# Local attention: eight scaled turns of the probabilities by TensorE, with diagonal matrices made on VectorE

## What was changed

Before, VectorE scales each half of the heads (r = 0, 1) of a tile's unnormalised probabilities by the reciprocal of the row sums, and TensorE turns the four 128x128 blocks of each half by transposes. After, VectorE takes one reciprocal of all eight row sums and builds, for each head, two 64x64 diagonal matrices (one for each window) of these reciprocals; TensorE multiplies the unscaled probabilities by the diagonals, which turns and scales them in one. These are 16 matmuls of 64 rows by 128 columns against 64x64, all ahead of the scores, and the results are laid out by window in place of by half. The orders change too: VectorE rotates k of tile t after `h_low` of t+1 in place of one slot earlier, GpSimd computes the inverse norms first in its slot, the second half of the row maxima and exponentials comes first, and the inverse norms `rr` get two buffers.

```diff
@@ GpSimd
                 def inverse_norms(t):
                     G = l * TILES + t
                     pool.wait_ge(S["ss_ok"], G + 1)
-                    if G:
-                        pool.wait_ge(S["q_ok"], G)
-                    pool.tensor_tensor(rr[:], ss[:, t % 2, :], half_neg[:], ALU.pow).then_inc(S["rr_ok"], 1)
+                    if G >= 2:
+                        pool.wait_ge(S["q_ok"], G - 1)
+                        pool.wait_ge(S["k_ok"], G - 1)
+                    pool.tensor_tensor(rr[:, t % 2, :], ss[:, t % 2, :], half_neg[:], ALU.pow).then_inc(S["rr_ok"], 1)
...
                 for t in range(TILES + 1):
-                    if t >= 1:
-                        q_added(t - 1)
                     if t < TILES:
+                        inverse_norms(t)
+                        q_added(t)
                         k_added(t)
-                        inverse_norms(t)
                         k_normed(t)
@@ ScalarE
                 def exps(t, r):
                     G, u = l * TILES + t, t % 2
-                    act.wait_ge(S["mx_ok"], 2 * G + r + 1)
+                    act.wait_ge(S["mx_ok"], 2 * G + 2 - r)
...
-                def pt_evac(t, r):
-                    act.wait_ge(S["pt_ps"], 2 * (l * TILES + t) + r + 1)
-                    A(wpT[:, r].rearrange("p g c -> p (g c)"), bank(turned[r]), ACT.Copy).then_inc(S["pt_ok"], 1)
+                def pt_evac(t, win):
+                    act.wait_ge(S["pt_ps"], l * TILES + t + 1)
+                    A(wpT[:, win], bank(turned[win]), ACT.Copy).then_inc(S["pt_ok"], 1)
...
                     if here(t - 2):
+                        pt_evac(t - 2, 1)
                         pt_evac(t - 2, 0)
                     if here(t):
                         k_evac(t)
-                    if here(t - 2):
-                        pt_evac(t - 2, 1)
                     if here(t - 1):
-                        exps(t - 1, 0)
+                        exps(t - 1, 1)
                     if here(t + 2) and l + t + 2:
                         h_evac(t + 2)
                     if here(t - 1):
-                        exps(t - 1, 1)
+                        exps(t - 1, 0)
                     if here(t):
+                        v_evac(t, t % 4)
                         q_evac(t)
                     if here(t + 2):
                         square(t + 2, 1)
-                    if here(t):
-                        v_evac(t, t % 4)
-                    if here(t + 2):
                         square(t + 2, 0)
@@ VectorE
-                def probs_norm(t, r):
-
-                    G, c, u = l * TILES + t, slice(4 * r, 4 * r + 4), t % 2
-                    dve.wait_ge(S["probs"], 2 * G + r + 1)
-                    wrinv = bank(3 + r, 4)
-                    V.reciprocal(wrinv, wrowsum[:, u, c]).then_inc(S["rinv_ok"], 1)
-                    dve.wait_ge(S["rinv_ok"], 2 * G + r + 1)
-                    V.tensor_tensor(wprob[:, r], wprob[:, r], wrinv.unsqueeze(2).broadcast_to([P, 4, P]), ALU.mult).then_inc(S["pn_ok"], 1)
+                def probs_diag(t):
+
+                    G, u = l * TILES + t, t % 2
+                    dve.wait_ge(S["probs"], 2 * G + 2)
+                    wrinv = bank(3, HEADS)
+                    V.reciprocal(wrinv, wrowsum[:, u, :]).then_inc(S["rinv_ok"], 1)
+                    if G:
+                        dve.wait_ge(S["pt_ps"], G)
+                    dve.wait_ge(S["rinv_ok"], G + 1)
+                    V.tensor_tensor(diag, ident64[:].unsqueeze(1).broadcast_to([P, HEADS, WINDOW]),
+                                    wrinv.unsqueeze(2).broadcast_to([P, HEADS, WINDOW]), ALU.mult).then_inc(S["dg_ok"], 1)
...
                     if here(t + 1) and l + t + 1:
                         h_low(t + 1)
+                    if here(t):
+                        rotate(t, 1)
                     if here(t - 2):
-                        probs_norm(t - 2, 0)
-                        probs_norm(t - 2, 1)
+                        probs_diag(t - 2)
                     if t == TILES:
                         group_low(0)
+                    if here(t):
+                        q_normed(t)
                     if here(t + 1):
-                        rotate(t + 1, 1)
                         sumsq(t + 1)
                     if here(t - 1):
+                        rowmax(t - 1, 1)
                         rowmax(t - 1, 0)
-                    if here(t):
-                        q_normed(t)
-                    if here(t - 1):
-                        rowmax(t - 1, 1)
                     if here(t - 3):
                         residual(t - 3)
@@ TensorE
-                def turn_probs(t, r):
+                def turn_probs(t):
                     G = l * TILES + t
-                    pe.wait_ge(S["pn_ok"], 2 * G + r + 1)
+                    pe.wait_ge(S["dg_ok"], G + 1)
                     if t + 1 < TILES:
-                        pe.wait_ge(S["v_ok" if r else "q_t"], G + 2)
-                    elif r:
-                        pe.wait_ge(S["v_ok"], G + 1)
-                    for g in range(HEADS // 2):
-                        last = tr(bank(turned[r], P, g * P), wprob[:, r, g, :], ident[:])
+                        pe.wait_ge(S["q_t"], G + 2)
+                        pe.wait_ge(S["v_ok"], G + 2)
+                    for i in range(HEADS):
+                        for win in range(2):
+                            rows = slice(win * WINDOW, (win + 1) * WINDOW)
+                            last = mm(bank(turned[win], WINDOW, i * WINDOW), wprob[rows, i // 4, i % 4, :], diag[rows, i, :],
+                                      start=True, stop=True)
                     last.then_inc(S["pt_ps"], 1)
...
                     if here(t - 1):
-                        turn_probs(t - 1, 0)
+                        turn_probs(t - 1)
                     if t == TILES - 1:
                         turn_h(0, 0)
                     if here(t):
                         wscores(t)
                     if here(t + 1):
                         turn_k(t + 1)
-                    if here(t - 1):
-                        turn_probs(t - 1, 1)
```

More of the change, by code:

```diff
@@ L56, in build_program @@
         identb = sb("identb", [P, P], bf16)
+        ident64 = sb("ident64", [P, WINDOW])
         causal = sb("causal", [P, P], bf16)
@@ L124, in build_program @@
         wkT = part(HEADS // 2, 2 * P)
-        part(BANK)
+        diag = part(2 * HEADS // 2, WINDOW)
         wv = part(4, INNER)
@@ L128, in build_program @@
         wprob = part(2, 4, P)
-        wpT = part(2, 4, P)
+        wpT = part(2, INNER)
         oT = part(HEADS // 2, P)
@@ L132, in build_program @@
         sums = sb("sums", [P, 2 * HEADS, 2])
-        rr = sb("rr", [P, 2 * HEADS])
+        rr = sb("rr", [P, 2, 2 * HEADS])
         q_nrm = part(INNER)
@@ L178, in build_program @@
             h_ld1 xt_ps h_hi h_t wa_hi wa_lo wf_hi wf_lo tab_ok q_ps k_ps v_ps q_sq k_sq ss_sum ss_ok rr_ok q_ok
-            q_rot k_rot q_sum k_sum k_ok q_t k_t sc_ps mx_ok probs pt_ps pt_ok rinv_ok pn_ok v_ok vs_hi0 vs_hi1 vs_lo0
+            q_rot k_rot q_sum k_sum k_ok q_t k_t sc_ps mx_ok probs pt_ps pt_ok rinv_ok dg_ok v_ok vs_hi0 vs_hi1 vs_lo0
             vs_lo1 o_ps ot_ok wo_ps q_turned k_turned hc_ld0 hc_ld1 c_step c_mv c_part c_rs c_hn c_t_ps c_hT c_hi c_lo
@@ L464, in k_normed @@
                     pool.tensor_tensor(k_rot.rearrange("p (h d) -> p h d", d=DH), rsum[:, INNER:].rearrange("p (h d) -> p h d", d=DH),
-                                       rr[:, HEADS:].unsqueeze(2).broadcast_to([P, HEADS, DH]), ALU.mult).then_inc(S["k_ok"], 1)
+                                       rr[:, t % 2, HEADS:].unsqueeze(2).broadcast_to([P, HEADS, DH]), ALU.mult).then_inc(S["k_ok"], 1)
                 for t in range(TILES + 1):
-                    if t >= 1:
-                        q_added(t - 1)
                     if t < TILES:
+                        inverse_norms(t)
+                        q_added(t)
                         k_added(t)
-                        inverse_norms(t)
                         k_normed(t)
@@ L741, in _ @@
             dve.wait_ge(S["iota0"], 4)
+            for lo in (0, WINDOW):
+                V.tensor_copy(ident64[lo:lo + WINDOW], ident[lo:lo + WINDOW, lo:lo + WINDOW])
             V.tensor_copy(identb[:], ident[:]).then_inc(S["zeroed"], 1)
@@ L977, in q_normed @@
                     V.tensor_tensor(q_nrm.rearrange("p (h d) -> p h d", d=DH), rsum[:, 0:INNER].rearrange("p (h d) -> p h d", d=DH),
-                                    rr[:, 0:HEADS].unsqueeze(2).broadcast_to([P, HEADS, DH]), ALU.mult).then_inc(S["q_ok"], 1)
+                                    rr[:, t % 2, 0:HEADS].unsqueeze(2).broadcast_to([P, HEADS, DH]), ALU.mult).then_inc(S["q_ok"], 1)
                 def rowmax(t, r):
@@ L1253, in qkv @@
                     elif t >= 2:
-                        pe.wait_ge(S["pt_ok"], 2 * (G - 1))
+                        pe.wait_ge(S["pt_ok"], 2 * (G - 2) + 1)
                     elif t:
```

(6 more changed lines are left out.)

## The program it belongs to

```python
def local_attention(q, k, v):
    b, h, n, d = q.shape
    w = n // WINDOW                                   # WINDOW = 64
    bq = q.reshape(b, h, w, WINDOW, d) * QK_SCALE
    ...
    bk, bv = (look_around(bk), look_around(bv))       # previous window, own window: 128 keys
    ...
    sim = jnp.einsum('bhwid,bhwjd->bhwij', bq, bk)
    ...
    sim = jnp.where(mask, -jnp.finfo(sim.dtype).max, sim)
    attn = jax.nn.softmax(sim, axis=-1)
    out = jnp.einsum('bhwij,bhwjd->bhwid', attn, bv)
    return out.reshape(b, h, n, d)

def _layer(x, wqkv, qs, ksc, wo, ...):
    h = shift_token(x)
    q, k, v = jnp.split(h @ wqkv, 3, axis=-1)         # then to heads
    q = l2norm(q) * qs
    k = l2norm(k) * ksc
    q, k = rotary_xpos(q, k)
    x = x + local_attention(q, k, v) @ wo             # heads put together
    ...                                               # shift, layer norm, gated MLP
```

## Where the time went without the edit

| what | value |
|---|---|
| time, median of 3 runs (lowest to highest) | 1535.65 us (1535.3 to 1537.12) |
| the profiled execution: its own time, its span | 1537.7 us, 1535.9 us |
| busy share of the span: PE, DVE, ACT, POOL | 94%, 87%, 80%, 67% |
| stretch 400 to 700 us (local attention): PE, DVE, ACT, POOL busy | 296.55, 291.34, 278.12, 252.82 us of 300 |
| granted TensorE clock in that stretch | 1.00 |
| one tile there: first k pass (L1151) of a tile to that of the next | 499.80 to 507.44 us: 7.64 us |
| chain that ended last, shares of the span | DVE 40%, PE 37%, issue 14%, ACT 7% |

### Its profile

The page is one execution under the profiler, slowest core; times in us unless marked ns, Lnnn a source line. Parts: engine busy times, 40 slices in busy tenths (PEclk is TensorE's granted clock), DMA queues, the critical chain, the costliest instruction groups (busy, mean ns, idle before and its releaser), DMA issues.

```text
span 1535.9 us, 44429 instructions
## 1 busy us (share of the span) xinstructions
PE 1450.4 (94%) x15904; PEld 1185.6 (77%) x15904; DVE 1331.2 (87%) x3283; ACT 1223.6 (80%) x3857; POOL 1021.5 (67%) x1013
## 2 busy tenths in 40 slices
PE   5999996999999999999889979999999999998997
PEld 3777774778888888888778857888888888876886
DVE  4787777999999999999767779999999999995776
ACT  3667664889999999999744448999999999996886
POOL 4334345888888888888422167888888888882555
PEclk9999998999999999999999989999999999999999
DMA  5100000111221222221111202221221221211132
GB/s 163 27 1 1 1 5 6 41 44 45 45 46 45 46 46 59 45 45 43 36 35 36 56 20 58 45 45 45 45 45 45 58 46 45 45 42 32 45 74 69
DMA packets 125817, 66.09 MB, mean 43 GB/s; under 512 B 89460, under 2 KB 108832, under 8 KB 125600
## 3 DMA queue, kind: packets, MB, share of 16 engines
q1 hardware_dynamic: 125600, 63.24, 17.8%
HBM read 8.92 MB, written 4.19 MB: 9 GB/s over the span
## 4 chain that ended last, share of the span: by engine, by line
DVE 40%; PE 37%; issue 14%; ACT 7%; POOL 1%; ACTq 0%; POOLq 0%; DVEq 0%
DVE wnegmax L982 11%; DVE sums L956 10%; DVE region L966 10%; PE PS L1151 7%; ACT region L598 5%; PE PS L1219 5%; PE PS L1153 5%; PE PS L1152 4%; PE PS L1408 4%; PE PS L1189 4%; DVE region L977 4%; PE PS L1204 2%; PE PS L1172 2%; DVE hT_lo L948 2%; DVE ys L1000 2%
## 5 line engine op out<-in xcount | busy, mean ns | idle before, releaser
L456 POOL TENSOR_TENSOR rr<-ss,half_neg 128x16 f32<-128x16 f32 x128 | 372.6, 2911 | 142.5 <-DVE region L977 142.3
L615 ACT ACTIVATE region<-PS,wnegmax 128x128 f32<-128x128 f32 x1024 | 366.2, 392 | 1.1 <-DVE wnegmax L982 1.1
L434 POOL TENSOR_TENSOR region<-region 128x512 f32<-128x512 f32 x256 | 323.0, 1281 | 28.9 <-DVE region L966 28.8
L966 DVE TENSOR_TENSOR region<-PS,tab 128x1024 f32<-128x1024 f32 x256 | 312.3, 1220 | 26.2 <-ACT region L598 12.3
L615 ACT ACTIVATION_READ_ACCUMULATOR region<-PS,wnegmax 128x1 f32 x1024 | 238.0, 232 | 0.0
L1151 PE MATMUL PS<-w_qkv_hi,hT_hi 128*128 128x512 f32 x384 | 178.3, 464 | 28.4 <-DVE hT_lo L948 17.0
L598 ACT ACTIVATE region<-PS 128x512 f32<-128x512 f32 x256 | 153.9, 602 | 49.5 <-PE PS L1153 49.2
L993 DVE TENSOR_TENSOR region<-region,PS 128x512 f32<-128x512 f32 x256 | 176.0, 688 | 8.8
L982 DVE TENSOR_REDUCE wnegmax<-PS 128x4 f32<-128x512 f32 x256 | 174.4, 682 | 3.8 <-PE PS L1328 3.8
L1288 PE MATMUL PS<-ident,region 128*128 128x128 f32 x1024 | 154.4, 273 | 6.8 <-DVE region L993 5.0
L630 ACT ACTIVATE region<-PS 128x512 f32<-128x512 f32 x256 | 156.2, 611 | 5.2 <-PE PS L1288 5.2
(11 more groups left out here) (137 smaller groups left out, 3252.6 us busy)
## 6 DMA issues: line engine op xcount, KB each, us to landing
region<-region SPq DMA_DIRECT2D x254, 128.0 KB, 2.3
xs<-in_L_attn_x SPq DMA_DIRECT2D x8, 512.0 KB, 4.0
region<-ys SPq DMA_DIRECT2D x128, 32.0 KB, 1.7
region<-ys SPq DMA_DIRECT2D x32, 128.0 KB
out<-ys SPq DMA_DIRECT2D x16, 256.0 KB, 2.4
region<-ys SPq DMA_DIRECT2D x128, 28.0 KB, 1.8
region<-ys SPq DMA_DIRECT2D x32, 112.0 KB
region<-ys SPq DMA_DIRECT2D x128, 3.8 KB, 2.0
```

The lines of the kernel that those rows point to most:

```text
L434: return pool.tensor_tensor(halves(rsum[:, s * INNER:(s + 1) * INNER]), halves(terms[:, s, 0, :]), halves(terms[:, s, 1, :])[:, :, ::-1, : ...
L456: pool.tensor_tensor(rr[:], ss[:, t % 2, :], half_neg[:], ALU.pow).then_inc(S["rr_ok"], 1)
L615: last = A(wprob[:, r, g, :], bank(3 + r, P, g * P), ACT.Exp, bias=wnegmax[:, h:h + 1], accum_out=wrowsum[:, u, 4 * r + g:4 * r + g + 1])
L966: V.tensor_tensor(terms[:, s].rearrange("p a (h d) -> p a h d", d=DH), bank(s).rearrange("p (h d) -> p h d", d=DH).unsqueeze(1).broadcast_ ...
```

## On the chip

New time over old: 1.1361, so slower.

The changed kernel takes 1745.68 us (median of 4 runs, 1743.76 to 1747.1) against 1536.26 us for the kernel before (median of 4 runs, one more than above): a ratio of 1.1361 (95% interval 1.1347 to 1.1375), 209 us slower. The profiled execution has a span of 1742.0 us, against 1535.9.

A forecast was written before the change was run, and what follows sets the result against it. The prediction took a loop through TensorE, ScalarE and VectorE to bound each tile: 4.48 + 1.75 + 0.30 + 0.28 + 1.23 = 8.04 us, 0.40 above 7.64. Over 128 tiles that adds 51 us: 1587 us, range 1528 to 1640.

The forecast's parts named there:

- it gets slower: Whole kernel: 1587 us forecast, with chances of 0.75 for slower, 0.05 for the same and 0.2 for faster.
- the saving on VectorE: VectorE loses one of two 0.69 us scalings and a small reciprocal: some 0.85 us a tile if alone.
- the rotation of k enters the loop: The k product must wait for VectorE's rotation of the tile before, behind the input's low part: 1.23 us more.
- The turn, taken as 1.15 us: TensorE's 32 instructions of 64 columns, sized by the values' row: 1.15 us in place of 0.60 ahead of scores.
- The forecast loop: One tile's way through TensorE, ScalarE and VectorE: 8.04 us, 0.40 above 7.64, 51 us over 128 tiles.
- The rest of the loop: Stations besides the turn: to the input's copy 1.75 us, copy 0.30, low part 0.28, rotation of k 1.23.
- a copy that moved: One copy that now comes earlier: 0.60 us taken off 2.35, leaving 1.75 us between ScalarE's two copies.
- the loop closes through ScalarE: ScalarE's exponentials and the rotation close the loop; if not, TensorE alone bounds the tile, about 7.5 us, 1518 us.
- TensorE's work stays near 7.6 us: TensorE's own work a tile, with no room for a saving: near 7.6 us at best.
- The one way past 1640 us: If the 64-row matmuls of the two windows do not overlap, the turn takes up to twice as long.

## Afterwards

### Why the prediction was wrong

The loss has two causes. The main one is TensorE's own work: the turn of the probabilities grew from 0.96 to 1.93 us a tile, because it now loads weights 32 times in place of 8, 128 columns each time. The second one is idle time: TensorE now waits in every tile, with the k product, for VectorE to rotate k of the tile before out of PSUM. A tile went from 7.64 to 9.17 us: 1.07 us more work on TensorE, of which the turn is 0.97 us, and 0.46 us more idle time.

Each part was undone alone. The changed kernel took 1745.7 us, 209 us more than the 1536.3 us before. With the old transposes put back, and every order left as changed, it took 1638.8 us. With only the rotation of k put back one slot earlier, and the diagonals kept, it took 1664.8 us. The two savings of 107 and 81 us do not add up to 209 us exactly; both together were not undone.

- **That it gets slower, and that TensorE has no room for the saving on VectorE: right.** TensorE was busy for 296.55 of 300 us before. VectorE's busy time fell by 19 us, and its row maxima only waited the longer for the scores (139.3 us in place of 3.8). The saving was smaller than the 0.85 us a tile that was forecast: VectorE's instructions add up to 1529 us before and 1477 now, 0.41 us a tile.
- **That the rotation of k enters the loop that sets the tile's time: right.** TensorE waits in every tile of the changed kernel for just this rotation, 18.1 us in a stretch of 300. Moving that one call back removed all of this idle time and 81 us.
- **The turn, taken as 1.15 us: the step that failed most.** It was sized by the matmuls of the values, which are as many instructions (32) with as many streamed columns (64), but have only 64 weight columns a load. The turn loads 128. With half of the streamed columns left out it still took 1.90 us; with half of the weight columns left out it took about 0.9 us. The forecast loop (one lap round the engines, one tile's time) was 8.04 us and the measured one 9.19; 0.78 us of the difference is this term (1.93 - 1.15).
- **The rest of the loop: right in its stations, 0.37 us short in their sizes.** The forecast went from the k product to ScalarE's copy of turned k, by way of the exponentials to ScalarE's copy of the turned input, then to the low part of the input and the rotation of k on VectorE. In the changed kernel's trace the same way takes 5.40 us to the copy of turned k (509.91 to 515.31; forecast 4.48, and 0.78 of the excess is the turn), 1.86 to the copy of the input (1.75), 0.37 to the low part (0.30), 0.20 to the rotation (0.28) and 1.36 to the next k product (1.23). Most of that comes from taking lengths of single records where the trace goes from start to start: the sum took out 0.60 us for the old turn, which held the scores up for 0.52, and 0.60 for a copy that moved, which was worth 0.48 (504.22 to 504.70 in the kernel before), and it left out the 0.14 us between the end of the rotation and the k product. With the old transposes put back, where the turn takes 1.02 us, the forecast's sum would give 7.91 us and the lap was 8.30, short by about as much.
- **That the loop closes through ScalarE: nearly.** The last to end before the low part began (517.54 us) was VectorE's rotation of q; ScalarE's copy of the input had ended at 517.47. The rotation of q stood behind the residual sum, and that had waited 0.15 us for TensorE's output projection. So several ways round were almost equally long, and which of them closes the loop is worth some 0.07 us of the miss.
- **That TensorE's work stays near 7.6 us: wrong by the same term.** It is 8.62 us a tile. So the kernel is slower even where nothing else holds TensorE up: with the rotation put back it was busy for 299.96 of 300 us, and the kernel still took 128 us more than the one before.
- **The one way past 1640 us that was named, windows that do not overlap: not what happened.** The windows do overlap. With the matmuls of one window all ahead of those of the other, the same loads took 3.32 us in place of 1.93 and the kernel 1973 us. With the overlap, the size of the loads and the longer loop were enough to pass 1640 us.

The Trainium skill, in "TensorE: Matmul & The Clock Gate", section "LDWEIGHTS (loading the stationary operand)", says that a weight load goes by its columns and not by its rows, columns/1.2 in ns, so about 107 ns for 128 columns even with 64 rows. The trace agrees: 104 ns a load with the windows one behind the other, at the full clock. By that rule 32 loads in two sets side by side would be estimated at 1.7 us, much nearer to the 1.93 measured than 1.15. Its section "The mechanism" says that a load overlaps the matmul in flight only where the row group differs; the 1.93 us by turns against 3.32 us apart go the same way. But the 104 ns with one row half behind the other are no longer than one load by the first rule, with no time added for a matmul's stream, so the runs do not bear out the "only".

### What to carry to other kernels

Price a TensorE replacement by its weight loads first: an f32 matmul here is two recorded instructions with a load each, so eight f32 transposes (0.96 us) became 32 loads of 128 columns (1.93 us), and the short streams of 64 columns saved nothing. When an operation moves across engines, write down every closed loop between them with the new order and add up each from start to start, for lengths of single records leave gaps out and count overlaps twice; taking a scaling of 0.69 us off an engine does nothing for the time if the loop got longer through another. And where two parts of a change each lengthen something, undo one at a time: the idle time and the work on the busiest engine show separately.

### What the runs showed that was not expected

- Halving the streamed columns from 64 to 32 changed the turn by only 0.03 us (1.93 to 1.90), while halving the weight columns about halved it (0.9).
- Alternating two row halves of the array took a load of 128 columns from 104 to 60 ns; the mere order of two loops was worth 228 us in this kernel, by estimate 180 us of it at the full clock and the rest in laps at a lower granted clock. (The order of PSUM banks changed with it.)
- The scaling of q on VectorE, the same operation as before but for its place and the buffer that it reads, went from 688 to 1079 ns on average, and the scaling of k on GpSimd from 1044 to 1314 ns. Since the changed order the two overlap in a lap (they begin at 501.42 and 502.09 us and last 1.09 and 1.31). In the trace of the kernel before, 125 of the 128 scalings of q had no GpSimd instruction beside them, and those lasted 0.68 us; in the changed kernel all 128 had one or more beside them, and 127 lasted 0.95 us or longer. Overlap alone is not the whole of it: before, VectorE's scaling of probabilities began at 500.69 us beside GpSimd's scaling of k, from 500.75, and took its usual 0.69; its second operand lies in PSUM. No run isolated it, and neither scaling lies on the loop, since VectorE waits behind its own for ScalarE's squares (78.6 us in all before the sums of squares).
